# A fused attention and mixture-of-experts kernel on 8 cores: the first half's expert outputs interleaved with its first layers, and two transposes put elsewhere

## The chip, the cores and the metric

One Trainium2 chip, 8 cores, each with one batch element of 512 tokens; nothing is exchanged between cores. The time is the device time in microseconds (us) of the slowest core. A core has TensorE (PE, with its weight loads shown as PEld), VectorE (DVE), ScalarE (ACT), GpSimd (POOL) and the queue that issues DMAs (SP). Each engine takes its instructions strictly in the order in which they were written, and the engines wait for one another by semaphores set by hand.

## The reference, cut to what matters

```
x = x + layernorm(attention(layernorm(x)))        # the kernel's x1
xt = layernorm(x)                                 # 512 tokens, 128 wide
shared = relu(xt @ sW1 + sb1) @ sW2 + sb2
probs = softmax(xt @ router_W + router_b)         # 15 experts
top_p, top_i = top_k(probs, 3)                    # cw: top_p at top_i, else 0
h = relu(einsum('nd,edh->neh', xt, eW1) + eb1)
ye = einsum('neh,ehd->ned', h, eW2) + eb2
routed = einsum('ned,ne->nd', ye, cw)
out = x + layernorm(shared + routed)
```

## The kernel before

Attention runs in eight units of four tiles of 128 rows. The last unit finishes the attention of the second half of the tokens (tiles 2 and 3); the first half (tiles 0 and 1) is done earlier, and its mixture-of-experts part has begun within the last unit. After that comes the part that matters here: `FFN_STEPS`, one written-out list of steps (stage, half, expert). Every engine walks through the same list and issues its own share of each step, so a place in the list is a place in four queues. In the steps, half 0 is the first half of the tokens and half 1 the second.

- `hidden(n, e)`: TensorE makes the first layer of expert e for half n in one of three banks (three matmuls, L524 to L526), and ScalarE applies the relu with its bias into `hidden`, which lies in the memory of `vu` (L1030). e = 15 is the shared expert.
- `expert(n, e)`: TensorE makes the output of the expert (L780, two products, four records) in one of three banks, taken in turn. For ten of the fifteen, VectorE multiplies by the gate and adds into `ffn` (L1395 for the first, then L1403, two instructions). For those in `SHARED` (of half 0: 0, 1, 4, 7, 10) ScalarE multiplies by the gate (`weigh_expert`, L1042, two instructions) and GpSimd adds (L466). A bank is used again when the expert three places earlier in the order has been added or weighed.
- the routing of half n: `x1_turned` (TensorE transposes, L721; ScalarE copies the high part, `y_high`, L981; VectorE the low part, `y_low`, L1181; GpSimd joins them, L448), `logits` (TensorE, L729; VectorE shifts them, L1349 to L1353), `exp_gates` (ScalarE, L1017), `gates` (VectorE, L1361 to L1365), `top_gates` (VectorE, L1372 to L1381, which ends with the write of `cw`, a view of `qu_t`), `gates_turned` (TensorE transposes `cw`, L738; ScalarE moves it to `cw_t`, L1023) and `gate_bias` (TensorE, L748 and L749, eight records; ScalarE, L1049).
- before the routing of half 1: `att_moved` (ScalarE, L975), `att_tokens` (TensorE transposes, L713), `att_stats`, `att_normalise`, `x1_stats`, `x1_normalise` (VectorE, with GpSimd's inverse root, L413).
- `finish(n)`: the last layer norm and the result.

In the list before, the first layers 6 to 14 of half 0 come first, with other stages between them, then the outputs 0 to 14 of half 0 in order, and from output 8 on each is followed by a first layer of half 1 (`HID_LAG = 8`). After `finish(0)` the outputs of half 1 alternate with its remaining first layers, and outputs 9 to 14 close the kernel.

In the last unit, TensorE runs the score rows, the products of the unit before (`attend`), the transposes of the four rows of probabilities (`transpose_rows`, L623), each of which waits for GpSimd's row scaling (L428), and, in between, `x1_turned(0)`.

Of the kernel before, what the change touches and what calls it, by code (L numbers as in the profile page):

```python
# [24 lines left out]
E = 15  # L25
# [38 lines left out]
def first_slots(u):  # L64

    return [c for c, (_, t) in enumerate(UNITS[u]) if t == 0]


def short_rows(u):

    return UNITS[u][-1][1] < HALVES[0][1]


def rows_of(u):

    return [c for _, a, b in runs_of(u) for c in range(b - 1, a - 1, -1)]
# [13 lines left out]
def p_place(u, c, j):  # L90

    t, first = UNITS[u][c][1], UNITS[u][0][1]
    if len(runs_of(u)) == 1:
        return (NT - 1) * j + t
    return (NT - 1) * (c // 2) + j + t if first == 0 else 2 * NT * (c // 2) + 2 * j + t - first
# [6 lines left out]
def attends_of(u):  # L102

    last = groups_of(u)[-1]
    every = [(run, j) for run in runs_of(u) for j in range(UNITS[u][run[2] - 1][1] + 1)]
    late = [(run, j) for run, j in every if any(run[1] <= c < run[2] and UNITS[u][c][1] >= j for c in last)]
    return [a for a in every if a not in late], late
# [1 line left out]

HID_LAG = 8
ADD_SHARED = 13
MAKE_RESULT = 0

# [2 lines left out]

def ffn_steps():

    after_hidden = {6: [("top_gates", 0)], 7: [("att_tokens", 1)], 8: [("att_stats", 1)], 9: [("att_normalise", 1)],
                    10: [("x1_stats", 1)], 11: [("gates_turned", 0)], 13: [("gate_bias", 0)]}
    after_expert = {0: [("x1_normalise", 1)], 3: [("x1_turned", 1)], 7: [("logits", 1)],
                    9: [("exp_gates", 1), ("gates", 1)], 10: [("top_gates", 1)], 12: [("add_shared", 0)],
                    13: [("gates_turned", 1)], 14: [("gate_bias", 1)]}
    steps = [("att_moved", 1, 0)]
    for e in range(EARLY_HIDDEN, E):
        steps.append(("hidden", 0, e))
        steps += [(stage, n, 0) for stage, n in after_hidden.get(e, [])]

    hidden = [("hidden", 1, e) for e in [E, *range(E)]]
    for e in range(E):
        steps.append(("expert", 0, e))
        steps += [(stage, n, 0) for stage, n in after_expert.get(e, [])]
        if e >= HID_LAG:
            steps.append(hidden.pop(0))
    steps.append(("finish", 0, 0))
    for e in range(E):
        if hidden:
            steps.append(hidden.pop(0))  # L140
        steps.append(("expert", 1, e))
        if e == MAKE_RESULT:
            steps.append(("result", 0, 0))
        if e == ADD_SHARED:
            steps.append(("add_shared", 1, 0))
    return steps + [("finish", 1, 0)]
# [3 lines left out]
EARLY_HIDDEN = 6  # L150
# [13 lines left out]
def tile(t, to=None):  # L164
    return slice(t * P, (t + 1 if to is None else to) * P)


def castle_moe(nc, x, w_qkv, w_out, router_w, router_b, s_w1, s_b1, s_w2, s_b2, e_w1, e_b1, e_w2, e_b2, out):
    ALU, ACT, AX = mybir.AluOpType, mybir.ActivationFunctionType, mybir.AxisListType
    ctx = ExitStack()  # L170
    with ctx:
        def sb(name, shape, dt=F32):
            return ctx.enter_context(nc.sbuf_tensor(name, shape, dt))
# [3 lines left out]
        hidden = vu[:, :, :].rearrange("p t n -> p (t n)").rearrange("p (e n) -> p e n", e=EA)  # L177
# [77 lines left out]
        logits, gates = sb("logits", [P, NT, E]), sb("gates", [P, NT, E + N_MAX - TOPK])  # L255
# [72 lines left out]
        def row_place(u, n):  # L328

            c = rows_of(u)[n]  # L330
            w = (UNITS[u][c][1] + 1) * P
            at = n % 2 * S // 2 if short_rows(u) else 0
            return b_rows[n // 2 if short_rows(u) else n % 2][:, at:at + w]
# [186 lines left out]
        def _(pe):  # L520
            mm = nc.tensor.matmul

            def mm3(dst, a_hi, a_lo, c_hi, c_lo, start=True, stop=True, skip=False):
                mm(dst, a_lo, c_hi, start=start, stop=False, skip_group_check=skip)  # L524
                mm(dst, a_hi, c_lo, start=False, stop=False, skip_group_check=skip)  # L525
                return mm(dst, a_hi, c_hi, start=False, stop=stop, skip_group_check=skip)  # L526
# [68 lines left out]
            def score_row(u, n):  # L595
                c = rows_of(u)[n]
                w = (UNITS[u][c][1] + 1) * P
                if n >= 2 and not short_rows(u):

                    pe.wait_ge(s["row_maxed"], NT * u + n - 1)  # L600
                if c in first_slots(u):
                    last = mm(row_place(u, n), q_first[:, first_slots(u).index(c), :], xn_t[:, 0:w], start=True, stop=True)  # L602
                else:
                    last = mm3(row_place(u, n), q_hi[:, tile(c)], q_lo[:, tile(c)], xn_hi[:, 0:w], xn_lo[:, 0:w])
                last.then_inc(s["row_made"], 1)
# [21 lines left out]
            def attend(u, products):  # L627

                early, late = attends_of(u) if products else ([], [])
                for (h, a, b), j in products:  # L630
                    t = max(j, UNITS[u][a][1])
                    c0 = a + t - UNITS[u][a][1]
                    c, at = slice(h * D, (h + 1) * D), p_place(u, c0, j) * P
                    done = ((h, a, b), j) == late[-1] and u in HALF_DONE
                    if j == UNITS[u][b - 1][1]:
                        if j == MID_TILE:

                            pe.wait_ge(s["mid_made"], 2)
                        last = mm(b_att[:, tile(j)], vp_whole[j][:, c], p_last[u % 2][:, b // HALF_TILES - 1, :],  # L639
                                  start=False, stop=done, skip_group_check=True)  # L640
                    else:
                        last = mm3(b_att[:, tile(t, t + b - c0)], vp_hi[:, j, c], vp_lo[:, j, c],
                                   p_hi[u % 2][:, at:at + (b - c0) * P], p_lo[u % 2][:, at:at + (b - c0) * P],
                                   start=u == 0 and ((h, a, b), j) == (early + late)[0], stop=done, skip=True)
                    if done:
                        last.then_inc(s["att_made"], 1)

            def unit(u):
                early, late = attends_of(u - 1) if u else ([], [])

                pe.wait_ge(s["qlo_made"], u + 1)
                if u == 0:
                    wait_values(10)
                score_row(u, 0)
                if u == 0:
                    wait_values(11)
                score_row(u, 1)
                if short_rows(u):
                    score_row(u, 2)
                    score_row(u, 3)  # L660
                if u == LAST - 1:

                    pe.wait_ge(s["pt_moved"], GROUP0[u - 1] + 2)
                    att_tokens(0)
                if u + 1 < NU:
                    lookahead_logits(u + 1)
                if u + 2 < NU:
                    project_u(u + 2)
                if u == 1:
                    wait_values(15)  # L670
                if u:

                    pe.wait_ge(s["pt_moved"], GROUP0[u] - 1)
                    attend(u - 1, early[:2])
                if not short_rows(u):
                    score_row(u, 2)
                attend(u - 1, early[2:4])
                if not short_rows(u):
                    score_row(u, 3)
                if u == LAST:  # L680

                    pe.wait_ge(s["pt_moved"], GROUP0[u])
                    x1_turned(0)
                attend(u - 1, early[4:])
                if u == 0:
                    value_group(14)
                    value_group(15)
                if u:

                    pe.wait_ge(s["pt_moved"], GROUP0[u])  # L690
                    attend(u - 1, late[:1])
                if u + 1 < NU:
                    project_q(u + 1)
                    lookahead_sum(u + 1)
                for g in range(len(groups_of(u))):
                    if g == 2 and u + 1 < NU:

                        pe.wait_ge(s["qlo_made"], u + 2)
                    if u == 0 and g < 2:
                        wait_values((14, 13)[g])  # L700
                    transpose_rows(u, g)
                    if g == 0 and u:
                        attend(u - 1, late[1:])
                    if u == LAST:
                        for todo in LAST_UNIT_STEPS[g]:
                            ffn_step(*todo)
# [186 lines left out]
            for u in range(NU):  # L893
                unit(u)

            early, late = attends_of(NU - 1)
# [659 lines left out]
```

## Time and profile before

| what | value |
|---|---|
| median of 3 runs | 131.97 us (131.82 to 132.41) |
| the profiled execution | 131.72 us, span 130.0 us on the slowest core (core 6) |
| spans of the 8 cores | 128.6 to 130.0 us |
| PE busy | 122.1 us, 94% of the span |
| DVE, ACT, POOL busy | 93.6, 87.8, 54.0 us |
| chain that ended last, by engine | PE 80%, DMA 8%, DVE 3%, issue 3% |

The span runs from the first to the last instruction of the core; what lies between it and the profiled execution's time is 1.7 us. "Busy" of PE counts overlapping, pipelined matmuls, so a PE that is shown as fully busy may still start its matmuls late by a tenth of a microsecond. The chain of waits shows that: it gives every matmul the time from the end of the one before it.

### The profile page before, as it was taken

The numbers are of one execution on the slowest core, as the hardware profiler recorded it, in microseconds if no ns is written. First come the engines' busy times: TensorE is split into PE (matmuls) and PEld (weight loads), VectorE is DVE, ScalarE is ACT, GpSimd is POOL, SyncE is SP. The second block draws the span as 40 slices with busy tenths as digits, with TensorE's granted clock in tenths as the row PEclk, the third lists the DMA queues.
The fourth block names the chain that finished last, engine by engine and source line by source line (L and its number), as shares of the span: only waits on it lengthen the run. The fifth ranks groups of instructions, "written<-read, shape, count | busy, mean of one in ns | idle before, by whom it ended". The sixth has DMA issues, their size and how long they took to land.

```text
span 130.0 us, 2664 instructions; the slowest of 8 cores (128.6 to 130.0 us)
## 1 busy us (share of the span) xinstructions
PE 122.1 (94%) x923; PEld 115.4 (89%) x923; DVE 93.6 (72%) x313; ACT 87.8 (68%) x233; POOL 54.0 (42%) x88
## 2 busy tenths in 40 slices
PE   6998999999999999999999999999999999999920
PEld 6986899978889999999999989988999999999910
DVE  0745474756896989586887799898763789965591
ACT  3044566477698899889896876875958856587500
POOL 6426000160134647384747565435502283167320
PEclk9999999999999999999999999999999999999996
DMA  5799994290000000000000000000000000001001
GB/s 105 167 180 326 312 311 135 51 280 2 5 5 0 0 0 5 0 0 0 8 0 0 0 0 3 5 0 0 3 0 5 0 0 0 5 0 43 0 0 40
DMA packets 7645, 6.49 MB, mean 50 GB/s; under 512 B 560, under 2 KB 6736, under 8 KB 7632
## 3 DMA queue, kind: packets, MB, share of 16 engines
q1 hardware_dynamic: 7632, 6.32, 18.2%
q8 instruction: 7, 0.11, 0.4%
q14 instruction: 6, 0.05, 0.1%
HBM read 6.06 MB, written 0.26 MB: 49 GB/s over the span
## 4 chain that ended last, share of the span: by engine, by line
PE 80%; DMA 8%; DVE 3%; issue 3%; SPq 1%; ACT 1%; POOLq 1%; POOL 1%; DVEq 0%; ACTq 0%
PE bank L524 15%; PE bank L526 14%; PE bank L525 14%; PE bank L780 9%; DMA vp_mid<-in_w_qkv 8%; PE bank L623 6%; PE bank L592 5%; PE bank L828 4%; PE bank L809 3%; PE bank L639 2%; PE bank L580 1%; PE bank L602 1%; DVE work L1237 1%; PE bank L748 1%; DVE xn L1165 1%
## 5 line engine op out<-in xcount | busy, mean ns | idle before, releaser
L428 POOL TENSOR_SCALAR work<-work,row_inv 128x512 f32<-128x512 f32 (+3 forms) x32 | 17.0, 536 | 16.8 <-DVE row_inv L1245 16.8
L956 ACT ACTIVATE work<-work,neg_max 128x512 f32<-128x512 f32 (+3 forms) x32 | 17.7, 556 | 8.3 <-DVE neg_max L1237 8.3
L780 PE MATMUL bank<-w,vu 128*128 128x128 f32 x120 | 16.9, 278 | 0.0
L1030 ACT ACTIVATE vu<-bank,b 128x256 f32<-128x256 f32 x32 | 14.2, 475 | 4.0 <-PE bank L526 3.9
L1237 DVE CUSTOM_DVE_ANT_0 work<-bank,work 128x512 f32<-128x512 f32 (+3 forms) x32 | 14.9, 482 | 1.8 <-POOL work L419 1.5
L780 PEld LDWEIGHTS bank<-w,vu 128*128 128x128 f32 x120 | 15.2, 191 | 0.2
L413 POOL TENSOR_TENSOR rstd<-var_eps,half_power 128x2 f32<-128x2 f32 x8 | 5.6, 703 | 19.6 <-DVE var_eps L1155 19.4
L1403 DVE SCALAR_TENSOR_TENSOR late<-bank,qu_t,late 128x128 f32<-128x128 f32 x38 | 10.9, 344 | 3.7 <-PE bank L780 3.6
L1181 DVE TENSOR_TENSOR p_lo<-bank,p_hi 128x384 fp32r<-128x384 f32 (+2 forms) x26 | 12.2, 491 | 1.1 <-ACT p_hi L968 1.0
L623 PE MATMUL bank<-ident,work 128*128 128x128 f32 x80 | 11.7, 275 | 0.0
L968 ACT ACTIVATE p_hi<-bank 128x384 fp32r<-128x384 f32 (+2 forms) x26 | 10.8, 455 | 0.5 <-PE bank L623 0.3
L419 POOL TENSOR_SCALAR_AFFINE_SELECT work<-work 128x512 f32<-128x512 f32 x8 | 5.1, 639 | 13.8 <-DVE work L1228 13.8
L524 PE MATMUL bank<-qu_hi,w_lo 128*128 128x256 f32 x32 | 10.9, 339 | 0.0
L623 PEld LDWEIGHTS bank<-ident,work 128*128 128x128 f32 x80 | 9.3, 142 | 0.5 <-DVE q_lo L1181 0.2
L524 PE MATMUL bank<-p_hi,vp_lo 128*128 128x256 f32 (+2 forms) x30 | 9.7, 322 | 0.0
L524 PE MATMUL bank<-xn_hi,q_lo 128*128 128x512 f32 (+2 forms) x24 | 9.4, 390 | 0.0
L525 PE MATMUL bank<-qu_lo,w_hi 128*128 128x256 f32 x32 | 9.0, 280 | 0.0
L526 PE MATMUL bank<-qu_hi,w_hi 128*128 128x256 f32 x32 | 8.9, 279 | 0.0
L466 POOL TENSOR_TENSOR late<-late 128x256 f32<-128x256 f32 x9 | 6.6, 730 | 5.6 <-ACT late L1042 5.5
L526 PE MATMUL bank<-p_hi,vp_hi 128*128 128x256 f32 (+2 forms) x30 | 8.8, 293 | 0.0
L525 PE MATMUL bank<-p_lo,vp_hi 128*128 128x256 f32 (+2 forms) x30 | 8.7, 291 | 0.0
L592 PE MATMUL bank<-vu,work 128*128 128x128 f32 x64 | 8.4, 274 | 0.0
(170 smaller groups left out, 373.1 us busy)
## 6 DMA issues: line engine op xcount, KB each, us to landing
w<-in_w_qkv SPq DMA_DIRECT2D x2, 512.0 KB, 10.8
late<-in_eW SPq DMA_DIRECT2D x1, 960.0 KB
w<-in_eW SPq DMA_DIRECT2D x1, 960.0 KB
work<-in_w_qkv SPq DMA_DIRECT2D x2, 256.0 KB, 6.7
work<-in_w_qkv SPq DMA_DIRECT2D x1, 512.0 KB, 9.9
vp_mid<-in_w_qkv SPq DMA_DIRECT2D x1, 512.0 KB, 10.7
vp_last<-in_w_qkv SPq DMA_DIRECT2D x1, 512.0 KB, 11.4
late<-in_w_out SPq DMA_DIRECT2D x1, 512.0 KB, 10.7
```

Of the source, the lines that this page charges most:

```text
L428: g.tensor_scalar(probs(u, c), probs(u, c), row_inv[:, c:c + 1], 1.0, ALU.mult, ALU.mult).then_inc(s["row_normed"], 1)
L524: mm(dst, a_lo, c_hi, start=start, stop=False, skip_group_check=skip)
L525: mm(dst, a_hi, c_lo, start=False, stop=False, skip_group_check=skip)
L526: return mm(dst, a_hi, c_hi, start=False, stop=stop, skip_group_check=skip)
L592: last = mm(b_la[:, tile(c)], la_t[:, c, :], vu[:, t, h * D:(h + 1) * D], start=True, stop=True)
L623: last = nc.tensor.transpose(p_bank(u, g)[:, at:at + P], probs(u, c)[:, tile(j)], ident[:, :])
L780: last = mm(YE_BANK[k % len(YE_BANK)][:, tile(t)], hidden[:, e, tile(t)], w2[:, e, :], start=True, stop=True)
L956: a(probs(u, c), probs(u, c), ACT.Exp, bias=neg_max[:, c:c + 1], scale=-1.0, accum_out=row_sum[:, c:c + 1]).then_inc(s["row_exped"], 1)
L1030: a(hidden[:, e, 0:w], HID_BANK[k % len(HID_BANK)][:, 0:w], ACT.Relu, bias=b1[:, e:e + 1]).then_inc(s["hid_ready"], 1)
L1181: return v.tensor_tensor(dst, src, hi.bitcast(F32), ALU.subtract)
L1237: v.tensor_tensor_reduce(out=probs(u, c), in0=row_place(u, n), in1=neg_silu[u % 2][:, c, S - w:S], scale=-1.0, scalar=BIG, op0=ALU.add, op ...
L1403: last = v.scalar_tensor_tensor(ffn[:, t, :], made, weight, ffn[:, t, :], ALU.mult, ALU.add)
```

## The change

It replaces the two nested rules that made the list for half 0 by a list written out. First layers 6, 7 and 8 come as before, but `gates_turned(0)` stands after layer 7 and `gate_bias(0)` after output 2. From layer 8 on, each first layer is followed by an output, in the order 2, 0, 3, 1, 5, 4, 6; outputs 7 and 8 follow. `x1_turned(1)` stands after layer 14, `logits(1)` after output 9 (before: after output 7), `exp_gates(1)` and `gates(1)` after first layer 1 of half 1 (before: after output 9, ahead of layer 0 of half 1), `top_gates(1)` after output 11 and layer 2 of half 1 (before: after output 10), `gates_turned(1)` after layer 4 of half 1 (before: ahead of it). In the last unit `x1_turned(0)` goes behind the fifth early product of the unit before.

```
-HID_LAG = 8
 def ffn_steps():
-    after_hidden = {6: [("top_gates", 0)], 7: [("att_tokens", 1)], 8: [("att_stats", 1)], 9: [("att_normalise", 1)],
-                    10: [("x1_stats", 1)], 11: [("gates_turned", 0)], 13: [("gate_bias", 0)]}
-    after_expert = {0: [("x1_normalise", 1)], 3: [("x1_turned", 1)], 7: [("logits", 1)],
-                    9: [("exp_gates", 1), ("gates", 1)], 10: [("top_gates", 1)], 12: [("add_shared", 0)],
-                    13: [("gates_turned", 1)], 14: [("gate_bias", 1)]}
+    hidden = [("hidden", 1, e) for e in [E, *range(E)]]
+    first_half = [("hidden", 6), ("top_gates", 0), ("hidden", 7), ("gates_turned", 0), ("att_tokens", 1),
+                  ("hidden", 8), ("att_stats", 1), ("expert", 2), ("gate_bias", 0), ("hidden", 9), ("att_normalise", 1),
+                  ("expert", 0), ("hidden", 10), ("x1_stats", 1), ("expert", 3), ("hidden", 11), ("expert", 1),
+                  ("hidden", 12), ("x1_normalise", 1), ("expert", 5), ("hidden", 13), ("expert", 4), ("hidden", 14),
+                  ("x1_turned", 1), ("expert", 6), ("expert", 7), ("expert", 8), ("next",), ("expert", 9), ("logits", 1),
+                  ("next",), ("expert", 10), ("next",), ("exp_gates", 1), ("gates", 1), ("expert", 11), ("next",),
+                  ("top_gates", 1), ("expert", 12), ("next",), ("add_shared", 0), ("expert", 13), ("next",),
+                  ("gates_turned", 1), ("expert", 14), ("next",), ("gate_bias", 1)]
     steps = [("att_moved", 1, 0)]
-    for e in range(EARLY_HIDDEN, E):
-        steps.append(("hidden", 0, e))
-        steps += [(stage, n, 0) for stage, n in after_hidden.get(e, [])]
-
-    hidden = [("hidden", 1, e) for e in [E, *range(E)]]
-    for e in range(E):
-        steps.append(("expert", 0, e))
-        steps += [(stage, n, 0) for stage, n in after_expert.get(e, [])]
-        if e >= HID_LAG:
+    for stage, *which in first_half:
+        if stage == "next":
             steps.append(hidden.pop(0))
+        elif stage in ("hidden", "expert"):
+            steps.append((stage, 0, which[0]))
+        else:
+            steps.append((stage, which[0], 0))
     steps.append(("finish", 0, 0))
...
                     score_row(u, 3)
+                attend(u - 1, early[4:])
                 if u == LAST:
 
                     pe.wait_ge(s["pt_moved"], GROUP0[u])
                     x1_turned(0)
-                attend(u - 1, early[4:])
```

## Rows read from the trace of the kernel before

**Rows 1.** Busy time by stretch: PE, PEld, DVE, ACT, POOL, clock, DMA share, GB/s.
```profile
97.67:107.47 9.80, 9.80 (x84) 9.46 (x82) 6.42 (x26) 7.45 (x21) 4.27 (x6) 1.00 0.01 2
...
124.30:127.30 3.00, 0.00 (x0) 0.00 (x0) 2.45 (x13) 0.00 (x0) 0.71 (x1) 1.00 0.00 0
```

**Rows 2.** Chain of waits, last unit of attention: start us, length us, what.
```profile
88.04 0.90 DVE xn L1165 x2
...
89.07 0.41 PE bank L721 x2
89.48 0.22 PE bank L639 x2
...
91.21 0.86 PE bank L623 x7
```

**Rows 3.** Chain of waits, from first layer 11 to `gates_turned(1)`, same columns.
```profile
99.79 0.27 PE bank L524
...
101.23 0.40 PE bank L748 x2
...
102.65 1.94 PE bank L780 x16
...
106.75 0.42 PE bank L729 x4
107.17 0.54 PE bank L780 x4
...
108.07 0.45 PE bank L780 x4
108.51 0.12 PE bank L524
...
111.71 0.36 PE bank L738 x2
```

**Rows 4.** GpSimd in order of time: start us, busy us, instruction [idle before, releaser].
```profile
90.67 0.70 POOL L428 TENSOR_SCALAR work<-work,row_inv 128x512 f32<-128x512 f32 x1 [0.38 <-DVE row_inv L1245]
...
110.11 0.73 POOL L466 TENSOR_TENSOR late<-late 128x256 f32<-128x256 f32 x1 [1.83 <-ACT late L1042]
```

**Rows 5.** ScalarE in order of time, same columns.
```profile
98.23 2.58 ACT L1030 ACTIVATE vu<-bank,b 128x256 f32<-128x256 f32 x6
100.71 0.38 ACT L1023 ACTIVATE cw_t<-bank 128x256 f32<-128x256 f32 x1
...
104.85 0.39 ACT L981 ACTIVATE qu_hi<-bank 128x256 fp32r<-128x256 f32 x1 [0.56 <-PE bank L721]
...
108.11 0.47 ACT L1030 ACTIVATE vu<-bank,b 128x256 f32<-128x256 f32 x1 [0.69 <-PE bank L526]
108.48 0.22 ACT L1017 ACTIVATE gates<-logits 128x30 f32<-128x30 f32 x1
...
109.35 0.63 ACT L1042 ACTIVATE late<-bank,qu_t 128x128 f32<-128x128 f32 x2
109.87 0.48 ACT L1030 ACTIVATE vu<-bank,b 128x256 f32<-128x256 f32 x1
```

**Rows 6.** VectorE in order of time, same columns.
```profile
95.28 0.18 DVE L1361 TENSOR_REDUCE route_sum<-gates 128x2 f32<-128x30 f32 x1 [0.29 <-ACT gates L1017]
...
95.92 0.25 DVE L1372 MAX8 top<-gates 128x8 f32<-128x15 f32 x2
...
96.83 0.19 DVE L1381 TENSOR_TENSOR qu_t<-gates,others 128x30 f32<-128x30 f32 x1
...
105.26 0.42 DVE L1181 TENSOR_TENSOR qu_lo<-bank,qu_hi 128x256 fp32r<-128x256 f32 x1
105.74 1.13 DVE L1403 SCALAR_TENSOR_TENSOR late<-bank,qu_t,late 128x128 f32<-128x128 f32 x4
...
110.19 0.67 DVE L1375 COPY chosen<-top 128x6 f32<-128x6 f32 x1
...
111.33 0.19 DVE L1381 TENSOR_TENSOR qu_t<-gates,others 128x30 f32<-128x30 f32 x1
```

## The prediction, made before the changed kernel was run

> **What bounds the kernel now.** I read the busy time by stretch first: from 97.67 to 107.47 us TensorE is shown busy for all 9.80 us, with VectorE at 6.42 and ScalarE at 7.45 [rows 1]. So the list for the first half cannot win by giving an idle TensorE work; there is no large hole in it. The chain of waits comes next, because it charges each matmul with the time since the end of the one before: there the small late starts show. Its price list is: a first layer .36 us behind an output (.12 for each record, L524), an output .44 to .45, so a pair .80 (from 108.07 to 108.87, where the next output follows the layer) [rows 3]; a pair of transposes .22, by the two records of the same kind of L639 [rows 2]. Against that list five places of TensorE are late: layer 11 (.27 for a record worth .12: .15), the first records of `gate_bias(0)` (.40 for .22: .18), each of two blocks of four outputs (1.94 for 1.78: .16, the second block is like the first), and `gates_turned(1)` (.36 for .22: .14) [rows 3]. Last I read the queues of ScalarE, VectorE and GpSimd in order of time, to see who sets those places and how long each link of the routing takes [rows 4 to 6]. The whole chain from here to TensorE's last layer is TensorE, so what is won or lost there should reach the end.
>
> I count in the chain's own clock, in which a matmul ends where the next piece begins.
>
> **Part 1: `x1_turned(0)` behind one more product.** TensorE waits for VectorE's normalised tiles, which end at 88.94, and the two transposes then end at 89.48 [rows 2]: a wait of this kind costs .54 from release to done, of which .22 is work, so about .33 of latency. The product that moves ahead of them costs .22 [rows 2] and now fills part of that wait. But three steps later the transposes of the third row (within the .86 of seven records of L623) need GpSimd's scaling, which ends at 90.67 + .70 = 91.37 [rows 4]; seven records at .11 are worth .77, so they are already about .1 late [rows 2]. What TensorE gains before is spent waiting there, since that scaling hangs on ScalarE and VectorE and not on the product moved. I take 0. The bounds are a loss of .1 (a longer wait has a longer latency) and a gain of .1 (the lateness that is there). If GpSimd's row were not the cover, the move would be worth .22.
>
> **Part 2: what the interleaving gives back.** `gates_turned(0)` may go ahead: `cw` of half 0 is written at 96.83 + .19 = 97.02 [rows 6], over a microsecond before its place. Counting back from layer 11 at 99.79, layer 7 ends at 98.53. From there, after: `gates_turned` and `att_tokens` to 98.98, then seven pairs of layer and output at .80, `gate_bias(0)` .89 (eight records at .11), `x1_turned(1)` .22 and outputs 7 and 8 at .445: TensorE could come to layer 15 of half 1 at 106.6. Before, it came there at 107.17 + .54 = 107.71, with `logits(1)` ahead of it, which is worth .52 (its .42 and the .10 that the output behind it takes over .44) [rows 3]: 107.19 without. The difference, .6, is the first four late places.
> Are the new waits met? `gate_bias(0)` follows at 99.78. ScalarE runs relus every .42 and moves the gates in .38 [rows 5]: relus 6 and 7 from 98.23, gates from 99.08 to 99.46. That is .3 ahead, where a wait of about .33 begins to cost: 0 to .1. `x1_turned(1)` at 105.06 needs the half-1 statistics, which only `gates_turned` (.22) and VectorE's adds push back; I take 0, at most .1. No other engine is bound there.
>
> **Part 3: layer 15 of half 1 and output 9.** Now `y_high(1)` stands in ScalarE's queue behind relu 14, whose matmuls end at 105.06. ScalarE is still weighing output 4 (made at 104.70, a weighing holds it .52 by 109.35 to 109.87), so relu 14 starts at 105.26, `y_high` at 105.68, and ends .39 later at 106.07 [rows 5]. `y_low` takes .42, to 106.5 [rows 6]. With the latency of .33 layer 15 can start at 106.85 instead of 106.6 and ends at 107.2: .25 lost. On VectorE the addition of output 6 is queued behind `y_low`: it starts .48 after it (105.26 to 105.74), at 106.57, and two instructions take .61 (four took 1.13, so .26 apart and .35 for the last) [rows 6], to 107.2. Output 9 takes output 6's bank, so it ends at 107.2 + .35 + .45 = 108.0, not 107.65: .35 more. Then `logits(1)` .52 and layer 0 .36, to 108.9. Before, layer 0 ended at 108.87 (its pair with output 9 began at 108.07) [rows 3]. So the .6 is spent by here: sum 0.
>
> **Part 4: the gates of half 1.** From `exp_gates(1)` to `gates_turned(1)` the chain loses room. ScalarE's `exp_gates` now stands behind relu 1 of half 1. That layer ends on TensorE at 108.9 + .80 = 109.7. ScalarE is in the weighing of output 10 (made 109.3, .52), so the relu starts at 109.9, the exponential .37 later (108.11 to 108.48), at 110.25, and ends .22 later [rows 5], at 110.5. VectorE then runs the three instructions of `gates`, .64 to the next (95.28 to 95.92), to 111.15; in its queue output 11 comes next, .52, to 111.65; then `top_gates`, 1.10 (95.92 to 97.02) [rows 6]: `cw` is written at 112.75. TensorE needs six steps from the end of layer 1 to `gates_turned(1)`: outputs 11, 12 and 13 and layers 2, 3 and 4, 3 x .80 = 2.4: it is there at 112.1. With .33 latency it can only start at 113.1: 1.0 lost. Before, `cw` was there at 111.33 + .19 = 111.52 [rows 6] and the transposes ended at 112.07, only .14 late [rows 3]. Everything behind on TensorE waits: output 14, layer 5, `gate_bias(1)`, all of half 1.
> Check against the place before: there the transposes ended at 112.07 with layer 4 still to come, so both were done at 112.4; after, layer 4 is done and the transposes end at 113.1 + .22 = 113.3: +.9 for the same work.
> Does something absorb it later? VectorE and GpSimd follow TensorE in half 1 and keep their distance: all are moved by the same amount. I take none.
>
> **Sum.** Part 1: 0; parts 2 and 3: -.6 + .6 = 0; part 4: 1.0 - .14 = +.86, which I round to +.85. The profiled execution goes from 131.72 to 132.57 and the median, which lies .25 above it, from 131.97 to 132.8.
>
> **A rule weighed.** `top_gates(1)` has a COPY of 128x6 elements that takes .67 and ends at 110.86, just as GpSimd's addition, 110.11 to 110.84, ends [rows 4, 6]: it looks held by it. The Trainium skill, SBUF — State Buffer, section "Who interferes with whom", says why: VectorE's copies can use a port pair that GpSimd shares, whoever issues first keeps it for the whole instruction, and the other blocks. This place agrees with the rule. By the rule the COPY after would be free, since at 111.9 no addition of GpSimd is due (output 10's is over by 110.8); if one were, up to .67 would be added.
>
> **Rivals.**
> (A) *The gates are there in time.* The three `gates` instructions and `top_gates` would have to end within 2.1 us of layer 1's end, against 3.05 worked out. Then the 1.0 is not paid: +.85 - 1.0 = -.15, 131.8, not slower. For it: the chain before was only .14 late, although GpSimd held one link. Against it: the exponential stands one pair later now and output 11 lies between.
> (B) *The gain of part 2 stays too*: ScalarE comes to `y_high(1)` early enough and A holds: -.75, 131.2, faster. Against it: relu 14 cannot start before its matmuls end.
> (C) *The port pair.* GpSimd's addition slips onto `top_gates(1)`: +.85 + .5 (between 0 and .67) = +1.35, 133.3.
> (D) *Part 4 is shorter by the addition of output 11* (.52): its two instructions overlap others, or the exponential comes earlier because ScalarE's weighing is done sooner: +.35, 132.3.
> The clock is no rival: it was still granted at 1.00 for 3 us after TensorE's last matmul [rows 1], and the longest wait here is 1 us.
>
> **How the numbers follow.** Forecast .58, A .16, B .08, C .10, D .08. For the forecast alone 132.5 to 133.1: part 1 gives -.1 to +.1, part 2's open waits 0 to +.2, and the links of part 4 (.3 where a weighing or an addition falls otherwise). The range that leaves out under 2 in 10 takes in A and C: 131.7 to 133.4. A measurement of this kernel tells about 0.5% (.66 us) from no change, so slower begins at 132.63: three quarters of the forecast's chance and C, .54; the rest of the forecast, A and D, .34; B and a part of A, .12.
>
> **What would show it.** In the changed kernel's profile: (1) the third row's transposes in the last unit start at the same time as before; (2) TensorE comes to layer 15 of half 1 about .6 earlier than before, less `logits(1)`; (3) output 9 ends at about 108.0; (4) `cw` of half 1 is written at about 112.75, and the largest wait of TensorE in this part, about 1 us, is ahead of L738; (5) half 1 runs as before, .85 later. It would be wrong if L738 starts without a wait, or if the distance between `gate_bias(1)` and TensorE's end is shorter than before.

## The result, and the profile after

| | before | after |
|---|---|---|
| median of 22 runs | 131.97 us | 132.4 us (132.12 to 132.8) |
| ratio to before | | 1.0037, 95% interval 1.0024 to 1.0050 |
| span of the slowest core | 130.0 us | 130.7 us (core 4) |

Five of the 22 runs of before were in a slower state of the chip (146 to 147 us); the ratios leave such runs out, which is why the ratio gives .49 us and the medians .43, and top_early, whose cores 4 and 5 were in that state, is read on core 1.

The change makes the kernel .37% slower: .49 us, between .32 and .66. That is the direction of the forecast (132.8) and inside its range, with a size of little more than half of the .85 us forecast, and below the .5% at which I had said "slower" begins.

The span differs by more than the change: this core's last unit of attention is .2 us later than in [rows 2, 3]. I therefore measure from a fixed point, the first record of `logits(0)`, to the start of the last twelve records of L780. Over that stretch the new kernel takes 28.26 us (93.30 to 121.56) on its slowest core, and the kernel before 27.76 (its chain, start us, length us, what):

```profile
93.11 0.38 PE bank L729 x4
...
120.87 1.35 PE bank L780 x12
```

The chain of waits of the changed kernel, same columns:

```profile
93.30 0.40 PE bank L729 x4
...
99.55 0.44 PE bank L780 x4
99.99 0.22 PE bank L748 x2
...
105.24 0.40 PE bank L721 x2
105.64 1.34 PE bank L780 x12
106.98 0.12 PE bank L524
...
107.34 0.65 PE bank L780 x4
107.99 0.35 PE bank L729 x4
108.34 0.21 PE bank L524
...
109.27 0.62 ACT late L1042 x2
109.90 0.37 ACT vu L1030
110.26 0.13 ACT gates L1017
...
110.41 0.20 DVE route_sum L1361
...
110.94 0.60 DVE late L1403 x2
...
112.36 0.20 DVE qu_t L1381
...
112.70 0.41 PE bank L738 x2
113.11 0.45 PE bank L780 x4
...
121.56 1.35 PE bank L780 x12
```

Up to `x1_turned(1)` every piece has its bare price: the layers .36, the outputs .44, `gate_bias(0)` .22 for each two records. Four of the five late places of [rows 3] are gone (the fifth, `gates_turned(1)`, comes below). Then three places are late that were not: `x1_turned(1)` (.40 for .22: .18), output 9 (.65 for .45: .20), and `gates_turned(1)`, where the chain leaves TensorE for ScalarE and VectorE and comes back at 112.70. In order of time TensorE shows that last hole directly (start, busy, instruction, idle before):

```profile
111.60 0.28 PE L525 MATMUL bank<-qu_lo,w_hi 128*128 128x256 f32 x1
111.71 0.28 PE L526 MATMUL bank<-qu_hi,w_hi 128*128 128x256 f32 x1
112.70 0.41 PE L738 MATMUL bank<-ident,qu_t 128*128 128x128 f32 x2 [0.71 <-DVE qu_t L1381]
```

Layer 4 ends at 111.71 + .28 = 111.99 and the transposes at 112.70 + .41 = 113.11: 1.12 for a work of .22, so .90 late, where [rows 3] had .14. The account: won .65 (four places) and .08 at `logits(1)`, which with the piece behind it was .17 late before (.42 + .54 in [rows 3], for .35 + .44) and is now .09 late (.35 + .21, for .35 + .12); lost .18 + .20 + .90 - .14 = 1.14. That is +.41, where the stretch shows 28.26 - 27.76 = +.50. The other .09 stands at no one place; it may lie in the hundredths of the many pieces between, whose prices are known only to .01.

VectorE in order of time around the first two of them:

```profile
104.07 1.08 DVE L1165 TENSOR_SCALAR xn<-late,mv,rstd 128x128 f32<-128x128 f32 x2 [0.31 <-POOL rstd L413]
105.07 0.60 DVE L1403 SCALAR_TENSOR_TENSOR late<-bank,qu_t,late 128x128 f32<-128x128 f32 x2
106.22 0.42 DVE L1181 TENSOR_TENSOR qu_lo<-bank,qu_hi 128x256 fp32r<-128x256 f32 x1 [0.55 <-ACT qu_hi L981]
106.56 1.11 DVE L1403 SCALAR_TENSOR_TENSOR late<-bank,qu_t,late 128x128 f32<-128x128 f32 x4
```

and GpSimd beside it:

```profile
104.08 0.73 POOL L466 TENSOR_TENSOR late<-late 128x256 f32<-128x256 f32 x1
```

`x1_normalise(1)` (L1165) takes 1.08 instead of the usual .60, with GpSimd's addition of output 1 beginning .01 after it and taking its usual .73. And the addition of output 6 starts at 106.56, .34 behind `y_low`; in [rows 6] the addition behind `y_low` had come .48 behind, and I had taken that as a price.

### The profile page after: what moved, and what is told of

It reads as the page before. It is cut to its first block, busy times and chain, and to the rows that moved or that the text cites. A ratio compares the mean times of both kernels' runs of the same rounds, so it can differ in the third digit from the quotient of the medians.

```text
span 130.7 us, 2664 instructions; the slowest of 8 cores (129.5 to 130.7 us)
## 1 busy us (share of the span) xinstructions
PE 122.8 (94%) x923; PEld 116.0 (89%) x923; DVE 93.7 (72%) x313; ACT 88.1 (67%) x233; POOL 53.9 (41%) x88
## 4 chain that ended last, share of the span: by engine, by line
PE 76%; DMA 8%; DVE 5%; issue 3%; ACT 3%; SPq 1%; POOL 1%; POOLq 1%; DVEq 0%; ACTq 0%
PE bank L524 14%; PE bank L526 14%; PE bank L525 14%; DMA vp_mid<-in_w_qkv 8%; PE bank L780 8%; PE bank L623 6%; PE bank L592 5%; PE bank L828 4%; PE bank L809 3%; PE bank L639 2%; PE bank L580 1%; PE bank L602 1%; DVE work L1237 1%; ACT late L1042 1%; DVE xn L1165 1%
## 5 line engine op out<-in xcount | busy, mean ns | idle before, releaser
L780 PE MATMUL bank<-w,vu 128*128 128x128 f32 x120 | 17.3, 277 | 0.0
L780 PEld LDWEIGHTS bank<-w,vu 128*128 128x128 f32 x120 | 15.4, 190 | 0.2
L623 PE MATMUL bank<-ident,work 128*128 128x128 f32 x80 | 11.9, 275 | 0.1
L623 PEld LDWEIGHTS bank<-ident,work 128*128 128x128 f32 x80 | 9.3, 142 | 0.7 <-POOL work L428 0.3
L837 PE MATMUL bank<-p_last 128*128 128x128 f32 x44 | 8.2, 364 | 1.1 <-DVE p_last L1476 1.1
L526 PE MATMUL bank<-qu_hi,w_hi 128*128 128x256 f32 x32 | 8.9, 279 | 0.0
L837 PEld LDWEIGHTS bank<-p_last 128*128 128x128 f32 x44 | 7.8, 276 | 1.1 <-DVE p_last L1476 1.1
L526 PE MATMUL bank<-p_hi,vp_hi 128*128 128x256 f32 (+2 forms) x30 | 8.8, 293 | 0.0
```

The source lines that it names most:

```text
L623: last = nc.tensor.transpose(p_bank(u, g)[:, at:at + P], probs(u, c)[:, tile(j)], ident[:, :])
L780: last = mm(YE_BANK[k % len(YE_BANK)][:, tile(t)], hidden[:, e, tile(t)], w2[:, e, :], start=True, stop=True)
L837: mm(b_att[:, 0:P], p_last[0][:, 0, :], p_last[0][:, 0, :], start=True, stop=True)
```

## The experiments

Every ratio is to the kernel before, run on the same chip. The column "stretch" is from the first L729 to the start of the last twelve records of L780 in the chain of core 1 in each kernel's profile; it repeats within .06 us from core to core of one profile, so it separates kernels that the times alone don't.

| kernel | ratio, 95% interval | stretch, us | against before |
|---|---|---|---|
| before | 1 | 27.74 | |
| after | 1.0037 (1.0024 to 1.0050) | 28.23 | +.49 |
| turn_only | .9986 (.9970 to 1.0002) | 27.75 | +.01 |
| list_only | 1.0032 (1.0005 to 1.0060) | 28.23 | +.49 |
| top_early | 1.0030 (1.0009 to 1.0051) | 28.20 | +.46 |
| gates_early | .9982 (.9959 to 1.0004) | 27.50 | -.24 |
| port_free | 1.0033 (1.0019 to 1.0046) | 28.31 | +.57 |
| y_early | 1.0011 (1.0000 to 1.0023) | 27.95 | +.21 |
| y_gates_early | .9962 (.9947 to .9977) | 27.23 | -.51 |
| old_tail | 1.0038 (1.0026 to 1.0051) | 28.35 | +.61 |

### turn_only and list_only: the two parts apart

```
 # turn_only: the kernel before, with
+                attend(u - 1, early[4:])
                 if u == LAST:
                     pe.wait_ge(s["pt_moved"], GROUP0[u])
                     x1_turned(0)
-                attend(u - 1, early[4:])
 # list_only: the changed kernel, with the same edit taken back
```

> The kernel before with only x1_turned(0) put behind the fifth early product. My theory: no change (within 0.1 us), because the transposes of the third row still end their wait on GpSimd's row scaling; the 0.22 us gained ahead of them shows up as a longer wait there (about 0.36 us to the first record instead of 0.15). Rival: the product fills the wait for the normalised tiles for good, 0.2 us faster.

> The changed kernel with x1_turned(0) back at its old place, so only the list is new. My theory: the same as the changed kernel, 0.4 to 0.5 us slower than before, all of it ahead of L738. Rival: the move of x1_turned(0) costs by itself and the list less, so this one is faster than the changed kernel by 0.1 us or more.

Measured: the stretch is that of before in the one and that of after in the other. The interval of turn_only ends at 1.0002, and its stretch begins behind the place of the edit, so the edit is also read where it is: in the chain of turn_only (core 1) the four records of L623 follow directly on GpSimd, which follows on ScalarE and VectorE:

```profile
87.49 0.89 DVE xn L1165 x2
...
89.02 0.82 ACT work L956 x2
...
89.86 0.17 DVE row_inv L1245
...
90.12 0.70 POOL work L428
...
90.87 0.66 PE bank L623 x4
...
92.56 0.39 PE bank L729 x4
```

TensorE's `x1_turned(0)` is not in this chain any more. The scaling ends at 90.12 + .70 = 90.82 and the four transposes at 91.53, .71 later; before it was the same .71 (91.37 [rows 4], and 91.21 + .86 = 92.07, with .01 of rounding, [rows 2]). And from the start of the normalised tiles to `logits(0)` it is 5.07 in both (87.49 to 92.56, and 88.04 [rows 2] to 93.11). The move of `x1_turned(0)` is worth nothing, and the list costs all of it.

### top_early and gates_early: the wait ahead of `gates_turned(1)`

```
 # top_early
-("exp_gates", 1), ("gates", 1), ("expert", 11), ("next",), ("top_gates", 1), ("expert", 12)
+("exp_gates", 1), ("gates", 1), ("top_gates", 1), ("expert", 11), ("next",), ("expert", 12)
 # gates_early
-("next",), ("expert", 10), ("next",), ("exp_gates", 1), ("gates", 1), ("expert", 11), ("next",), ("top_gates", 1), ("expert", 12)
+("next",), ("exp_gates", 1), ("gates", 1), ("expert", 10), ("next",), ("top_gates", 1), ("expert", 11), ("next",), ("expert", 12)
```

> The changed kernel with top_gates(1) directly behind gates(1), ahead of output 11, so VectorE adds output 11 after the gates. My theory: the wait of TensorE ahead of L738 is set by this chain of VectorE, so it shrinks by the 0.52 us of the addition, from 0.88 to 0.36 us late, and the time is 0.5 us less than the changed kernel's, about that of before. Rival: TensorE is held later in half 1 by another engine anyway, so the wait only moves and the time stays at 0.4% above before.

> The changed kernel with exp_gates(1) and gates(1) ahead of output 10 (behind first layer 0 of half 1) and top_gates(1) directly behind output 10. My theory: the wait ahead of L738 goes altogether (cw of half 1 is written about a microsecond earlier, even if its COPY is held by GpSimd's addition of output 10 for about 0.5 us), so the 0.9 us come back: 0.4 us faster than before, ratio 0.997. Rival: other late places of the interleaving (the bank of output 7 or 9, y_low) grow into the gap and it is no faster than before.

Measured, top_early: the wait ahead of L738 shrinks, from .90 to .50 late and not to the .36 expected (the addition's .52 is out of the chain, but from the start of `gates` to `top_gates` it now takes .64, as `top_gates` needs the gates and the addition did not), and the time stays: the stretch is .03 shorter than after. The end of its chain up to output 14 (core 1):

```profile
111.18 0.20 DVE qu_t L1381
...
111.52 0.41 PE bank L738 x2
...
112.04 0.68 PE bank L780 x4
```

Output 14 takes the bank of output 11, whose addition now runs behind the gates. It ends at 112.04 + .68 = 112.72, where its .45 behind the transposes would have made 112.38: .34 of the .40 that was won is paid there. The rival was right about the total, and the reason is the next bank, not an engine in half 1. Both links, the gates and the addition of output 11, stand one behind the other on VectorE whichever comes first, and TensorE needs both within one output.

Measured, gates_early: the hole goes, L738 has its bare .22, and the stretch is .73 shorter than after. Against before it is .24 shorter, not the .4 expected, and the interval of the ratio takes in 1. The chain is TensorE alone again (core 1):

```profile
111.03 0.22 PE bank L738 x2
111.24 0.62 PE bank L780 x4
```

Output 14 is still .17 late on output 11's addition, which is what is missing from the .90. On VectorE the COPY of `top_gates(1)` is held by GpSimd's addition of output 10, for .27 (its other place took .17):

```profile
109.43 0.44 DVE L1375 COPY chosen<-top 128x6 f32<-128x6 f32 x1
```

```profile
109.11 0.73 POOL L466 TENSOR_TENSOR late<-late 128x256 f32<-128x256 f32 x1 [1.93 <-ACT late L1042]
```

The COPY ends at 109.87, GpSimd at 109.84. L738 doesn't wait for it. Whether it is free is not shown: the addition of output 11 starts right behind `top_gates(1)` on VectorE, so the .27 holds it back as well, and it is on that addition that output 14 is .17 late.

### port_free and y_early: the losses ahead of output 9

```
 # port_free
-("expert", 3), ("hidden", 11), ("expert", 1), ("hidden", 12), ("x1_normalise", 1), ("expert", 5), ("hidden", 13), ("expert", 4), ("hidden", 14), ("x1_turned", 1)
+("expert", 3), ("hidden", 11), ("x1_normalise", 1), ("expert", 5), ("hidden", 12), ("expert", 1), ("hidden", 13), ("expert", 4), ("hidden", 14), ("x1_turned", 1)
 # y_early: the same, and the end ("expert", 4), ("x1_turned", 1), ("hidden", 14)
```

> The changed kernel with outputs 1 and 5 of half 0 exchanged and x1_normalise(1) ahead of output 5, so GpSimd's addition of output 1 no longer falls on VectorE's x1_normalise(1). My theory: the two instructions of L1165 take 0.60 us again instead of 1.08, and the 0.18 us that x1_turned(1) is late on TensorE go, but the total does not move (within 0.1 us of the changed kernel), because output 9 is still held by output 6's addition, which stands behind y_low, which stands behind relu 14 on ScalarE. Rival: the port pair is what costs here, and the total falls by 0.18 us or more.

> port_free with x1_turned(1) moved ahead of first layer 14. My theory: y_high no longer stands behind relu 14, so y_low and the addition of output 6 come about 0.37 us earlier, output 9 is not held, and 0.3 to 0.4 us go from the total; the wait ahead of L738 stays at 0.88 us, since its chain starts at first layer 1 of half 1: about 0.1 us over before, ratio 1.001. Rival: the wait ahead of L738 grows by what was won ahead of it, and the total stays at 1.004.

Measured, port_free: on its slowest core L1165 takes .60, and L721 .22; the total is not better, and the stretch is .08 longer than after.

```profile
103.61 0.60 DVE L1165 TENSOR_SCALAR xn<-late,mv,rstd 128x128 f32<-128x128 f32 x2 [0.31 <-POOL rstd L413]
...
105.85 0.42 DVE L1181 TENSOR_TENSOR qu_lo<-bank,qu_hi 128x256 fp32r<-128x256 f32 x1 [1.12 <-ACT qu_hi L981]
```

```profile
104.79 0.22 PE bank L721 x2
105.01 1.45 PE bank L780 x12
106.46 0.26 PE bank L524
...
106.95 0.67 PE bank L780 x4
```

VectorE is ready .6 earlier and waits 1.12 for `y_high`, which stands behind relu 14. TensorE's .18 come back as .11 in the outputs 6 to 8, .14 in layer 15 and .02 more in output 9. Measured, y_early: once `y_high` is ahead of relu 14, the stretch is .28 shorter than after (.36 shorter than port_free), just under the .3 to .4 expected. Its chain (core 1) shows what was left:

```profile
104.29 0.27 PE bank L721 x2
...
104.92 1.39 PE bank L780 x12
...
106.66 0.44 PE bank L780 x4
```

Output 9 has its bare .44, but `x1_turned(1)` is still .05 late (.27 for .22) and the outputs 6 to 8 another .05 (1.39 for the 1.34 of after): .18 + .20 - .05 - .05 = .28. The hole ahead of L738 has the same length as after: the gates' chain moves along with TensorE.

### y_gates_early: both together

> y_early and gates_early together. My theory: the two losses lie one behind the other and both come back: 0.35 + 0.72 us less than the changed kernel, that is about 0.55 us less than before, ratio 0.996. Rival: with both gone another engine holds TensorE and it is no better than gates_early (0.998).

Measured: 131.03 us (130.73 to 131.19) against 131.36 for before on the same chip, ratio .9962; the stretch is 1.00 shorter than after. The two losses add up (.28 + .73 = 1.01), and against before it is .51 less where .55 was expected; the rival, another engine holding TensorE, did not show. This version beats both kernels.

### old_tail: the interleaving with the gates where they were

```
+("expert", 7), ("logits", 1), ("expert", 8), ("next",), ("expert", 9), ("exp_gates", 1), ("gates", 1),
+("next",), ("expert", 10), ("top_gates", 1), ("next",), ("expert", 11), ("next",),
+("expert", 12), ("add_shared", 0), ("next",), ("expert", 13), ("gates_turned", 1), ("next",),
+("expert", 14), ("gate_bias", 1), ("next",)
```

> The changed kernel with everything behind output 6 in the order of the kernel before: logits(1) after output 7, exp_gates and gates(1) after output 9, top_gates(1) after output 10, gates_turned(1) after output 13. My theory: logits(1) then waits about 1 us for y (joined by GpSimd at about 107.3 in the clock of the changed kernel), while the wait ahead of L738 goes: about 0.7 us over before, ratio 1.005 to 1.006, no better than the changed kernel. Rival: the gates' new places were the only loss, and with the old ones the interleaving is 0.4 us faster than before.

Measured, in the chain of the slowest core:

```profile
105.04 0.91 PE bank L780 x8
...
106.90 0.62 PE bank L729 x4
107.52 0.54 PE bank L780 x4
...
112.06 0.22 PE bank L738 x2
```

and GpSimd's join on that core:

```profile
106.12 0.73 POOL L448 TENSOR_TENSOR xn_t<-qu_hi,qu_lo 128x256 f32<-128x256 f32 x1 [0.32 <-DVE qu_lo L1181]
```

Outputs 6 and 7 end at 105.94. `logits(1)` waits for the join, which ends at 106.12 + .73 = 106.85, and is done at 107.52: 1.58 for a work of .35, more than a microsecond late. The join itself waited for `y_low`, with GpSimd idle for .32 before it. The wait ahead of L738 is gone (.22), as expected. The stretch is .61 over before (expected: about .7), and the ratio 1.0038 where 1.005 to 1.006 was expected. The rival, a gain of .4 with the old places, is ruled out. So the interleaving brings TensorE to the old place of the logits before y exists. Their new place takes that wait away: in gates_early, where only the gates are moved earlier again, the logits keep their new place and neither of the two long waits is there. The wait at `gates_turned(1)` is one that the new places of the gates make.

## Why the prediction was right in kind and too large

- **What bounds it** (TensorE, late by tenths): right. The changed kernel's pieces have the prices of [rows 3], and what is lost on TensorE reaches the end: +.49 to +.50 in the stretch, +.49 by the ratio.
- **Part 1, 0**: right, by turn_only, with the cover named (the same .71 behind GpSimd's scaling with and without the move).
- **Part 2, -.6**: the four places are gone (-.65), but `x1_turned(1)`, taken as on time with at most .1 lost, lost .18: -.47. I had not placed GpSimd's addition of output 1 beside `x1_normalise(1)`.
- **Part 3, +.6 (.25 at layer 15 and .35 at output 9)**: the term that was mis-sized most. It measured 0 and .20. (Times of the changed kernel are compared here after taking off .19, by which this core is later, 93.30 against 93.11.) The chain named (relu 14, `y_high`, `y_low`, addition of output 6, bank of output 9) is the one that holds output 9: y_early, which takes `y_high` from behind relu 14, is .36 shorter than port_free. But the .25 is not a loss on top of the .18 of `x1_turned(1)`: TensorE, already .18 late, met its operand at layer 15 just in time, and where it is on time, in port_free, layer 15 is .14 late and the outputs ahead of it .11. The step from `y_low` to the next addition is .34 and not the .48 of [rows 6], and `y_high` ended about .07 earlier than worked out (106.00 for 106.07).
- **`logits(1)`**: taken at .52 with the record behind it, measured .35 plus .09: .08 less, a gain that the prediction did not have.
- **Part 4, +1.0 - .14**: mechanism right, and the largest loss (gates_early takes it away). It measured .90. Of its links the addition of output 11 (.52) and `top_gates` (1.09 for 1.10) were as worked out; from the start of `gates` to the addition it took .53 instead of .64, as the two are on one engine and the addition needs nothing from `gates`.
- **Sum**: -.47 + .20 - .08 + .90 - .14 = +.41, and .09 at no one place, make the +.50 of the stretch, instead of -.6 + .6 + 1.0 - .14 = +.86. Part 3 is .40 smaller, part 4 .10 and `logits(1)` .08; part 2 gives .13 less. What was too dear were gaps between two rows of before which also held another wait: the .48 behind `y_low` ended when output 5 was made (104.81 + .89 = 105.70 [rows 3], the addition starts at 105.74), and the .64 held `top_gates`, which needs the gates.
- **Where the number fell**: 132.4 lies in the stated range but just outside the 132.5 to 133.1 given for the forecast alone, and nearest to rival D's 132.3. Some of the agreement is luck, as errors of .40 and .13 had opposite signs.
- **Rivals**: A (the gates in time) did not happen. Of B, most of the gain of part 2 did stay (up to layer 0 of half 1 the changed kernel is .27 ahead: 93.30 to 108.79 against 93.11 to 108.87 [rows 3]), but A's condition failed, and so its total. D's price is near, not its cause: the addition of output 11 took its full .52 in the chain, and overlapped only the last .11 of `gates`. C: GpSimd did fall on a VectorE instruction, but on `x1_normalise(1)`, for .48, not on `top_gates(1)`. This is the rule that the Trainium skill gives in SBUF — State Buffer, "Who interferes with whom", for VectorE's `tensor_scalar` and copies beside GpSimd; the runs agree that one is held by the other (1.08 against .60 in port_free without the neighbour, .44 against .17 for the COPY, which was issued .32 behind GpSimd). Who issued first can't be told at `x1_normalise(1)`, where the records begin .01 apart. What such a hold costs was not its length: .48 on VectorE was .18 on TensorE, and none of that in the total, since `y_high` was not ready anyway.

What stays open: where the .09 of the stretch lies, whether the COPY held in gates_early costs part of the .17 of output 14, and whether turn_only's .14%, which no stretch shows, is more than noise.

## What to carry to other kernels

Interleaving two kinds of work on an engine that is already full wins only the tenths by which it was late; look at the chain of waits, not at its busy share, for how much there is. Moving a stage later in a shared list moves it in every queue: count the bound engine's steps from the last link it feeds to the step that waits, and compare with the links between; here 2.4 us against 2.9 (layer 1 ends at 109.25 + .36 = 109.61, `cw` is written at 112.55). Take the price of a link from a place where nothing else can lie in the gap, and after shortening one link look at the next user of the same engine or bank, which is where top_early's gain went.

## What the runs showed of the hardware

A matmul's wait has to be met earlier than its turn in the chain. In the kernel before, `cw_t` of half 0 was moved by 100.71 + .38 = 101.09 [rows 5], .14 ahead of the piece of L748 that follows at 101.23, and that piece still took .18 too long [rows 3]. TensorE's weight loads in order of time (the kernel before, core 6) show the wait:

```profile
100.84 0.19 PEld L526 LDWEIGHTS bank<-qu_hi,w_hi 128*128 128x128 f32 x1
101.14 0.30 PEld L748 LDWEIGHTS bank<-b,cw_t 128*128 128x128 f32 x2
```

The load before L526's came at 100.71, .13 ahead of it; L748's came .30 behind it, .05 after `cw_t` was there. So it did wait, and the chain, which counts from the end of the matmul before, doesn't show it. A long wait costs about .34 from the release to the end of the work beyond the work itself (`cw` is written at 112.36 + .19 = 112.55, and the transposes, worth .22, end at 113.11). The interleaved order ran with no loss of more than .01 for a pair of layer and output: four such pairs take 3.20 in the changed kernel's chain, .80 each for .35 + .44. And TensorE's clock stayed at 1.00, the level of 2.4 GHz, through the hole of .90 (busy time by stretch of the changed kernel, columns as in [rows 1]):

```profile
107.00:112.50 5.50, 4.99 (x42) 4.65 (x41) 3.67 (x22) 3.65 (x10) 1.88 (x3) 1.00 0.00 0
112.50:123.00 10.50, 10.30 (x90) 10.26 (x91) 6.80 (x28) 7.02 (x20) 5.16 (x7) 1.00 0.06 15
```
